# Expert weights loaded in two transfers per matrix in place of one

**Profiler page.** How to read it: one execution, slowest core, us unless ns; L and a number is a source line. 1 busy time by engine, 2 the same in 40 slices (tenths; PEclk the granted TensorE clock), 3 DMA queues, 4 the chain that set the end, 5 groups by cost and what they waited for, 6 DMA issues and landing times. The chain is left out here.

```text
span 718.3 us, 9015 instructions
## 1 busy us (share of the span) xinstructions
PE 674.1 (94%) x3229; PEld 407.6 (57%) x3229; DVE 331.2 (46%) x809; ACT 161.1 (22%) x259; POOL 219.1 (31%) x209
## 2 busy tenths in 40 slices
PE   3999999899999998999999999999999999999881
PEld 2587878688787854554554554554554554454330
DVE  5887567738977782232232332332223233232220
ACT  4833115613110321111111111111111111121110
POOL 4637546416646413002112022112202022111111
PEclk9999999789999999999999999999999999999997
DMA  9201015710766798499999999999999999999972
GB/s 322 65 1 59 1 30 192 265 57 1 272 237 281 282 347 295 154 368 344 403 404 391 367 388 396 396 400 364 396 390 404 357 400 389 395 398 372 387 276 40
DMA packets 52347, 202.67 MB, mean 282 GB/s; under 512 B 7331, under 2 KB 7459, under 8 KB 51920
## 3 DMA queue, kind: packets, MB, share of 16 engines
q1 hardware_dynamic: 36512, 169.23, 59.5%
q0 software_dynamic: 8928, 21.33, 12.6%
q10 hardware_dynamic: 6864, 11.54, 4.3%
HBM read 178.66 MB, written 23.59 MB: 282 GB/s over the span
## 5 line engine op out<-in xcount | busy, mean ns | idle before, releaser
L618 POOL DMA_INDIRECT out_dram<-ym,midx x32 | 51.3, 1603 | 303.3 <-DVE ym L1245 129.5
L1560 PE MATMUL bank<-w_sb,xT 128*64 128x384 f32 x768 | 129.1, 489 | 0.8 <-ACT xT L841 0.8
L1348 PE MATMUL bank<-x_hi,w_parts 128*128 128x512 f32 x384 | 122.7, 402 | 4.5 <-DVE x_lo L954 3.2
L1581 PE MATMUL bank<-w_sb,guT 128*64 128x512 f32 x384 | 88.0, 593 | 3.4 <-issue 2.4
L1560 PEld LDWEIGHTS bank<-w_sb,xT 128*64 128x64 f32 x768 | 52.9, 137 | 63.9 <-issue 59.8
L1348 PEld LDWEIGHTS bank<-x_hi,w_parts 128*128 128x128 f32 x384 | 74.2, 194 | 21.9 <-DVE x_lo L954 4.0
L1348 PE MATMUL bank<-x_lo,w_parts 128*128 128x512 f32 x192 | 75.2, 400 | 0.0
L1185 DVE TENSOR_TENSOR gu<-sg,bank 128x384 f32<-128x384 f32 x32 | 17.7, 553 | 110.6 <-issue 103.7
L1481 PE MATMUL bank<-sh_sb,xS 128*128 128x384 f32 x192 | 63.9, 486 | 0.0
L1581 PEld LDWEIGHTS bank<-w_sb,guT 128*64 128x64 f32 x384 | 27.7, 137 | 52.3 <-issue 51.4
L1481 PEld LDWEIGHTS bank<-sh_sb,xS 128*128 128x128 f32 x192 | 35.7, 191 | 22.3
(11 more groups left out here) (180 smaller groups left out, 948.7 us busy)
## 6 DMA issues: line engine op xcount, KB each, us to landing
w_sb<-in_L_ffn_w_down SPq DMA_DIRECT2D x64, 768.0 KB
w_sb<-in_L_ffn_w_gate SPq DMA_DIRECT2D x48, 768.0 KB
w_sb<-in_L_ffn_w_up SPq DMA_DIRECT2D x48, 768.0 KB
extra<-in_L_ffn_w_gate SPq DMA_DIRECT2D x16, 768.0 KB
extra<-in_L_ffn_w_up SPq DMA_DIRECT2D x16, 768.0 KB
ring<-in_L_attn_x SPq DMA_DIRECT2D x14, 256.0 KB, 3.5
xt_dram<-xwT ACTq DMA_DIRECT2D x12, 256.0 KB, 3.3
xS<-xt_dram SPq DMA_DIRECT2D x12, 256.0 KB, 13.6
```

The costliest lines, as they stand in the source:

```text
L618: pool.indirect_dma_start(out=out[:, :], out_offset=bass.IndirectOffsetOnAxis(ap=midx[j % 3][u][:, :], axis=0), in_=ym[u][:, :], in_offset ...
L1348: ins = pe.matmul(ps[u][:, :], w, xp, start=(n == 0), stop=(n == len(parts) - 1))
L1560: ins = pe.matmul(ps[e * C:(e + 1) * C, 0:I], xT[:, c, e * C:(e + 1) * C], gate_up(2 * j + u, e, k)[:, c, :], start=(c == 0), stop=(c == K ...
L1581: ins = pe.matmul(pair_bank(j, u)[e * C:(e + 1) * C, :], guT[0][:, c, e * C:(e + 1) * C], down(2 * j + u, e)[:, c, :], start=(c == 0), sto ...
```

**Old kernel.**

| what | value |
|---|---|
| time, median of 3 | 720.43 us (720.08 to 721.06) |
| the profiled execution's own time | 720.08 us |
| its span | 718.3 us |
| TensorE (PE) matmul busy | 674.1 us, 94% |
| VectorE, ScalarE, GpSimd busy | 46%, 22%, 31% |
| PE busy from 300 to 650 us | 50.00 us of each 50 us |
| moved by DMA | 202.67 MB, mean 282 GB/s |
| granted clock of TensorE, mean | 0.983 |

**Task.**

```python
logits = xf @ w_router.T
top_vals, top_idx = jax.lax.top_k(logits, K)             # K = 4 of E = 64 experts
w_tok = jax.nn.softmax(top_vals.astype(jnp.float32), axis=-1)
...
x_ec = xf[tok_ec]                                        # C = 64 tokens of each expert
g = jax.nn.silu(jnp.einsum('ech,ehi->eci', x_ec, w_gate))  # H = 512, I = 384
u = jnp.einsum('ech,ehi->eci', x_ec, w_up)
y = jnp.einsum('eci,eih->ech', g * u, w_down)
contrib = (y * w_ec[..., None]).reshape(-1, h)
combined = jnp.zeros_like(xf).at[tok_ec.reshape(-1)].add(contrib)
combined = combined + jax.nn.silu(xf @ w_sh_gate) * (xf @ w_sh_up) @ w_sh_down
```

**Change tried.** The constant that says in how many column pieces a matrix is loaded goes from one to two. Each matrix of an expert then comes as two transfers of 128 x 3,072 bytes, and the count that TensorE waits for doubles with it.

```diff
-PIECES = 1
+PIECES = 2
 FILL = 2 * PIECES * 16
```

**Outcome.** The edit cost 0.92% of the run time.

| what | before | after |
|---|---|---|
| time, median of 4 | 720.74 us (720.08 to 721.27) | 727.42 us (726.48 to 728.10) |
| ratio, with its 95% interval | | 1.0092 (1.0075 to 1.011) |
| the profiled execution's own time | 720.08 us | 726.94 us |
| its span | 718.3 us | 725.1 us |
| last ym copied, start | 704.38 us | 714.36 us |

What follows compares the result with a forecast made beforehand. The prediction took TensorE and the DMA engines as both full in the expert stage, with weights binding at the end. 720.4 + 4 (later weights) - 2 (quicker adds) = 722.4 us, between 715.5 and 735.

Steps and rivals of the forecast that it cites:

- the sum: Whole kernel: 720.4 us, plus 4 us for later last weights, minus 2 us won by scatter-adds, gives 722.4 us.
- DMA and TensorE both full, the weights binding only at the end: Expert stage: TensorE gapless 300 to 650 us, DMA at nine tenths or more from 300 us; last up weights just in time.
- the lead: Weight stream: being ahead of TensorE, it had some time to lose before added packet time reached the end; no size given.
- 7 ns for a packet, 1,536 for each engine, 10 us in all: DMA engines, whole kernel: fixed cost of 24,576 added packets, about 0.3 us a pair; another transfer mix could hide 15 ns.
- the line: Packet cost estimate: through q1 (187 ns for 4,635 bytes) and q10 (72 ns for 1,681 bytes), leaving 7 ns per packet.
- 3 to 6 us of it reach the last weights: End of weight stream: of 10 us added per engine, 3 to 6 us delay the last weights and the end; 4 taken.
- 2 us won by the adds: Final scatter-adds: shorter packets save perhaps 1.5 us in each of the last four; at most 4.5 us winnable, 2 taken.
- the opposite case: End of kernel: packet cost hidden, last add some 4 us earlier, 716.5 us; faster by over 0.2% had chance 0.34.

**Why the sum was too small, though the direction was right.**

The main cause is the fixed time of the added, shorter packets on DMA engines that were already full. With 3,072-byte packets and the number of transfers left alone the kernel took 727.98 us and moved 377 GB/s from 400 to 640 us, where the kernel before took about 720.5 us at 388 GB/s; the change itself took 727.42 us at 377 GB/s. With twice the transfers but packets of 6,144 bytes (even partitions in the one, odd in the other) it took 720.01 us at 388 GB/s. So it is the shorter and more numerous packets and not the second transfer, its issue or its completion. Packets of 1,536 bytes gave 356 GB/s and 752.51 us.

Point by point:

- **DMA and TensorE both full, the weights binding only at the end.** Right in the main. From 400 to 640 us TensorE lost nothing; its waits for weights began after 650 us, as the lead was spent. Two details differ. The DMA engines were said to be at nine tenths or more in every slice to the last, but the row of the kernel before has 7 and 2 tenths in its last two slices: the stream of weights ends at about 695 us, and at about 705 us after the change. And the up weights of the last pair, the only ones waited for before, were not waited for after the change; those of the three pairs ahead of it were.
- **7 ns for a packet, 1,536 for each engine, 10 us in all.** Half right. The completion writes were missed, so each engine had 1,728 more, and a packet took 10.7 ns of queue time: 18.6 us. What that costs in rate is less. From 400 to 640 us, 240 x (388/377 - 1) = 7.0 us was lost while TensorE went through about 240 / 13.7 = 17.5 pairs of experts (one in 13.7 us on average), each with 54 added packets for an engine: 945 packets, 7.4 ns net. Packets of a quarter of the length gave 7.6 ns. The 7 ns were thus near the net price, by luck, since the line had been drawn through the queue times of two queues, and that kind of time turned out at 10.7 ns.
- **3 to 6 us of it reach the last weights; the sum took 4.** This is the step that failed: about 10 us reached the end in place of 4. The 4 us were a guess at how much the lead and the idle start would swallow. The stretch in which the queue stays full runs from about 340 to 690 us, and there every added packet counts: 1.9 + 7.0 + 1.5 = 10.4 us by the rates. The last ym (the last pair's result, ready to be added) came 9.98 us later. Splitting the first 14 pairs alone moved it by 2.2 us, the last 18 alone by 8.2 us. These two come from one trace each and agree with the rates of the same runs (2.7 and 8.3 us). The start does absorb: all 1,728 packets at 7.4 ns are 12.8 us, of which some 10 us reached the end. But most of the stream lies behind it.
- **2 us won by the adds.** The term was a little small and its reason only part of it. The last add stood 4.5 us behind its data and now stands 1.5 us behind, so 3.0 us came back, because the late data no longer queue behind the adds. The adds themselves were hardly quicker. The four that went out from 660 to 689 us took 8.2 to 8.6 us in flight, on average 8.4 us; after the change the five from 655 to 700 us took 8.5, 7.7, 7.7, 8.5 and 7.7 us, on average 8.0 us. That is 0.4 us each, where 1.5 us had been expected.
- **The sum.** 720.4 + 10.0 - 3.0 = 727.4 us with the measured terms, and 727.42 us was measured; the forecast was 722.4 us, 2.0 us over the kernel before in place of 6.7 us. The largest chance, 0.48, stood on slower, and the time lay in the range; the opposite case, in which a packet's fixed time is hidden and only the adds gain (716.5 us), fell.

How the 10.0 us arise at the end can be followed on TensorE. Before:

```profile
681.25 2.80 PE L1581 MATMUL bank<-w_sb,guT 128*64 128x512 f32 x12 [1.28 <-issue]
...
686.17 2.80 PE L1560 MATMUL bank<-extra,xT 128*64 128x384 f32 x16
```

After:

```profile
691.84 4.49 PE L1581 MATMUL bank<-w_sb,guT 128*64 128x512 f32 x12 [2.14 <-issue]
...
698.45 5.38 PE L1560 MATMUL bank<-extra,xT 128*64 128x384 f32 x32
```

The down matmuls of the third last pair start at 691.84 us where they started at 681.25 us, 10.6 us later. They then take 4.49 us in place of 2.80 us, 1.7 us more, while the granted clock is 0.73 in place of 1.00. From the gate matmuls of the last pair to the last ym the way is then 2.3 us shorter, 714.36 - 698.45 = 15.9 us in place of 704.38 - 686.17 = 18.2 us, as waits fall away that the kernel before had there (0.99 us for the up weights among them). 10.6 + 1.7 - 2.3 = 10.0 us.

**What to carry to other kernels.**

Where DMA engines stay full for hundreds of microseconds, count packets as well as bytes: a load whose rows are cut in half pays a few nanoseconds for each added packet, and only the part of the kernel with idle DMA forgives it. Find where the DMA engines become full (here their share stays at 1.03 or more from 340 us on) and, if the load is already waited for at the end, charge everything behind that point in full, then take off what the chain at the end already leaves idle. If a load must be cut into more transfers, cut it by whole rows that still spread over all partitions. This kernel is the only one measured.

**What the runs showed of the hardware that was not expected.**

- **Partition halves.** Two transfers of 64 rows each ran at 272 GB/s when the one had partitions 0 to 63 and the other 64 to 127, and at 388 GB/s when they had the even and the odd ones: 819.98 to 915.06 us in four executions against 720.01 us. The Trainium skill, "SBUF — State Buffer", section "Door 1: The DMA port swizzle (why `[64,N]` ≈ `[32,N]`)", says that partitions 0 to 63 reach only eight of the sixteen DMA ports. The loss with halves agrees, though no trace shows the ports themselves. The same page of the Trainium skill, section "Can I just issue two DMAs to hit both halves?", says that the only way to hit all ports is one transfer that spans all 128 partitions. For the rate this does not hold here: the run with even and odd partitions had 64 rows in each transfer and the full 388 GB/s, and the measurement decides.
- **The size of a transfer.** Halving it from 768 KB to 384 KB cost nothing in a queue that stays full (720.01 us and 388 GB/s with whole rows in the halved transfers).
- **The clock after short waits.** From 670 to 680 us after the change the granted clock was 0.83, and from 690 to 695 us 0.73, between its full level of 2.4 GHz and the lower one of 1.2 GHz, after TensorE had stood still for 2.22 us and 2.14 us within a run of such waits. A wait of this length is not enough by itself: the one of 2.12 us before 663.41 us was followed by the full clock (1.00 from 660 to 670 us), and so was one of 2.21 us at 672.26 us in the kernel with the last 18 pairs split. What decides it stays open. The groups of matmuls there took 4.23 us and 4.49 us where they take 2.80 us. Before the change the clock was 1.00 in both stretches. The windows after the change:

```profile
660.00:670.00 10.00, 7.31 (x40) 3.40 (x37) 3.03 (x10) 1.28 (x2) 1.98 (x2) 1.00 1.04 382
670.00:680.00 10.00, 7.78 (x36) 2.77 (x34) 0.61 (x2) 0.49 (x1) 1.58 (x1) 0.83 1.05 370
680.00:690.00 10.00, 8.79 (x49) 3.85 (x45) 2.73 (x10) 1.77 (x3) 1.55 (x1) 1.00 1.04 385
690.00:695.00 5.00, 3.16 (x10) 1.29 (x12) 0.35 (x1) 0.00 (x0) 0.00 (x0) 0.73 1.05 372
```
